# Spectral mixing block: VectorE writes the signed copies of the row spectra, and several waits, reads and taps change places

## The diff under test

VectorE, in place of ScalarE, makes the signed mirrored copies in the D1 units, after ScalarE's copy into `staged`; the write of the rows waits for that copy alone (`rows_staged`). The sums of the middle rows come one post unit earlier on VectorE. Three more taps run early, beside the D2 and A units, one fewer beside the last post units, and the last four taps, which were six spread over T1 0 to 2, all stand ahead of T1 0's other work. The centre taps come after A 1, 3, 5 and 7. A tap waits for the chunk below its rows only where it reads it. SyncE issues the column read of group g + 2 before the write of group g - 1, and TensorE does both D4 0 and D4 1 ahead of E0 0.

```diff
--- before.py
+++ after.py
@@ -24,11 +24,12 @@
 CONV_ROWS = 16
 NCONV = S // CONV_ROWS
 CONV_OPS = len(TAPS) * 2
-CONV_EARLY = {("D2", 1): 4, ("D2", 2): 2, ("D2", 3): 3, ("D2", 4): 5, ("D2", 5): 2, ("D2", 6): 2, ("D2", 7): 2, ("A", 6): 5, ("A", 7): 3}
-CONV_PER_POST = [1, 2] + [1, 3] * 6 + [2, 1]
-ROW_TAPS = [3, 2, 1]
+CONV_EARLY = {("D2", 0): 4, ("D2", 1): 4, ("D2", 2): 2, ("D2", 3): 3, ("D2", 4): 3, ("D2", 5): 2, ("D2", 6): 2, ("D2", 7): 2, ("A", 6): 5, ("A", 7): 4}
+CONV_PER_POST = [1, 2] + [1, 3] * 6 + [1, 1]
+ROW_TAPS = 4
 LEAD_TAPS = {3: 3, 4: 3, 5: 3, 6: 3, 7: 3}
 MIDDLE = NCONV - 1
+LOWEST = sum(t // 3 < 2 for t in TAPS) * 2
 PSLOTS = 3
 NST = 4
 SLOT_FREE = ("G", "G2", "E0", "E1")
@@ -147,7 +148,7 @@
     order += [("D2", 7), ("D3", 6), ("D3", 7)]
     reduce_next(6)
     reduce_next(7)
-    order += [("E0", 0), ("D4", 0), ("D4", 1), ("E1", 0), ("P0", 0), ("P1", 0)]
+    order += [("D4", 0), ("D4", 1), ("E0", 0), ("E1", 0), ("P0", 0), ("P1", 0)]
     for i in range(1, NG):
         order += [("E0", i), ("E1", i)]
         if i + 1 < NG:
@@ -276,6 +277,7 @@
         gram_mm = sem("gram_mm")
         sq_ready = sem("sq_ready")
         im_ready = sem("im_ready")
+        rows_staged = sem("rows_staged")
         z_re = sem("z_re")
         z_fix = sem("z_fix")
         centred = sem("centred")
@@ -397,7 +399,7 @@
 
             def write_rows(g, b, last):
 
-                wait_emptied(sp, ("D1", g), b, last)
+                sp.wait_ge(rows_staged, g + 1 + NG * b)
                 for h in range(2):
                     sp.dma_start(scr1[2 * row_group(g) + h].rearrange("s p c -> p s c"),
                                  staged[S * h:S * (h + 1), g % NST].rearrange("p (s c) -> p s c", s=4)
@@ -451,11 +453,11 @@
                 next_x(3)
                 next_x(4)
                 for g in range(NG):
-                    if g >= 1:
-                        write_columns(g - 1, b, last)
                     if g + 2 < NG:
                         wait_filled(sp, ("D2", g), b, last)
                         read_tiles(cols, columns, g + 2, cols_full)
+                    if g >= 1:
+                        write_columns(g - 1, b, last)
                     if 1 <= g < 4:
                         next_x(g + 4)
                 write_columns(NG - 1, b, last)
@@ -856,16 +858,8 @@
                         if n >= NST:
                             act.wait_ge(written[n % NST], 32 * (n // NST) + WR_PER * b)
                         spec = pslot[:, k, :].rearrange("p (a m c) -> p m a c", a=2, m=2)
-                        nc.scalar.activation(staged[:, n % NST].rearrange("p (m a c) -> p m a c", m=2, a=2), spec, ACT.Copy)
-                        mirror = half_sq[:, i % 2, :].rearrange("p (m c) -> p m c", m=3)
-                        if row_group(i) < NG - 1:
-                            nc.scalar.activation(mirror[:, 0:2, :], spec[:, 1, :, :], ACT.Copy,
-                                                 scale=sign[:, 0:1]).then_inc(emptied[k], 1)
-                        else:
-                            nc.scalar.activation(mirror[0:S, 0:2, :], spec[0:S, 1, :, :], ACT.Copy, scale=sign[0:S, 0:1])
-                            nc.scalar.activation(mirror[S:P, 0, :], spec[S:P, 1, 1, :], ACT.Copy, scale=sign[S:P, 0:1])
-                            nc.scalar.activation(mirror[S:P, 1:3, :], spec[S:P, :, 0, :], ACT.Copy,
-                                                 scale=sign[S:P, 1:2]).then_inc(emptied[k], 1)
+                        nc.scalar.activation(staged[:, n % NST].rearrange("p (m a c) -> p m a c", m=2, a=2), spec,
+                                             ACT.Copy).then_inc(rows_staged, 1)
                         if i == 1:
                             relu(MIDDLE, CONV_OPS * NCONV * b)
                         if i in (2, 3):
@@ -887,9 +881,9 @@
                         if i + 1 < NCH:
                             split_high(i + 1, 1)
                         pad_chunk(i, k)
-                        if i in (2, 4, 6, 7):
+                        if i % 2 == 1:
                             wait_emptied(act, ("A", i), b)
-                            centre({2: 0, 4: 1, 6: 2, 7: 3}[i])
+                            centre(i // 2)
                     elif kind == "D2":
 
                         wait(u)
@@ -967,14 +961,14 @@
                 nc.vector.tensor_tensor(fxl[:, tiles, :], xs[:, k % 2, tiles, :], fxh[:, tiles, :].bitcast(F32),
                                         ALU.subtract).then_inc(x_low, 1)
 
-            def conv_step(n, base, centre_base, chunks=None):
+            def conv_step(n, base, centre_base, below):
+
 
                 j, tap, t = n // CONV_OPS, TAPS[n % CONV_OPS // CT], n % CT
                 if n % CONV_OPS == 0:
                     dve.wait_ge(centred, CT * (j + 1) + centre_base)
-                    if chunks is not None:
-                        c = min(2 * j + 2, NCH - 1)
-                        dve.wait_ge(emptied[c % PSLOTS], c // PSLOTS + 1)
+                if n % CONV_OPS == LOWEST and j < NCONV - 1:
+                    below(2 * j + 2)
                 if n >= CT:
                     dve.wait_ge(tapped, n - CT + 1 + base)
                 nc.vector.scalar_tensor_tensor(out=conv_out(t, j), in0=conv_view(t, j, tap),
@@ -1002,26 +996,32 @@
                 for blk in range(CT):
                     even_sum(blk, b)
 
+            def below_lead(k):
+
+                dve.wait_ge(emptied[k % PSLOTS], k // PSLOTS + 1)
+
             lead = 0
             for k in range(NCH):
                 for half in range(2):
                     split_low(k, half, 2 * k + half + 1)
                 for _ in range(LEAD_TAPS.get(k, 0)):
-                    conv_step(lead, 0, 0, chunks=True)
+                    conv_step(lead, 0, 0, below_lead)
                     lead += 1
             for n in range(lead, CONV_OPS * MIDDLE):
-                conv_step(n, 0, 0, chunks=True)
+                conv_step(n, 0, 0, below_lead)
             middle_rows(0)
-            for n in range(CONV_OPS * MIDDLE, CONV_OPS * NCONV - sum(ROW_TAPS)):
-                conv_step(n, 0, 0, chunks=True)
+            for n in range(CONV_OPS * MIDDLE, CONV_OPS * NCONV - ROW_TAPS):
+                conv_step(n, 0, 0, below_lead)
 
             def batch(b, last):
                 wait = lambda u: wait_filled(dve, u, b, last)
                 count = [0]
-                row_tap = [CONV_OPS * NCONV - sum(ROW_TAPS)]
                 conv_base = CONV_OPS * NCONV * (b + 1)
                 centre_base = CT * NCONV * (b + 1)
                 early = [0]
+
+                def below(k):
+                    wait_emptied(dve, ("A", k), b)
 
                 def step(ins, name=None, wait_for=True):
 
@@ -1048,7 +1048,7 @@
 
                     if not last:
                         for _ in range(CONV_EARLY.get(u, 0)):
-                            conv_step(early[0], conv_base, centre_base)
+                            conv_step(early[0], conv_base, centre_base, below)
                             early[0] += 1
 
                 for u in (order_last if last else order):
@@ -1057,12 +1057,11 @@
                         continue
                     k = slot(u, last)
                     if kind == "T1":
+                        if i == 0:
+                            for n in range(CONV_OPS * NCONV - ROW_TAPS, CONV_OPS * NCONV):
+                                conv_step(n, CONV_OPS * NCONV * b, CT * NCONV * b, below)
                         if i in (1, 2):
                             even_low(i - 1)
-                        if i < len(ROW_TAPS):
-                            for _ in range(ROW_TAPS[i]):
-                                conv_step(row_tap[0], CONV_OPS * NCONV * b, CT * NCONV * b)
-                                row_tap[0] += 1
                         if i == 3:
                             dve.wait_ge(relu_done, NCONV * CT * (b + 1))
                             dve.wait_ge(wrapped, 2 * (b + 1))
@@ -1083,6 +1082,17 @@
                             step(nc.vector.tensor_reduce(tot[:], sums[:], AX_X, ALU.add), "tot")
                             step(nc.vector.tensor_reduce(tsq[:], ssq[:], AX_X, ALU.add), "tsq")
                     elif kind == "D1":
+                        dve.wait_ge(rows_staged, i + 1 + NG * b)
+                        spec = pslot[:, k, :].rearrange("p (a m c) -> p m a c", a=2, m=2)
+                        mirror = half_sq[:, i % 2, :].rearrange("p (m c) -> p m c", m=3)
+                        if row_group(i) < NG - 1:
+                            nc.vector.tensor_scalar(mirror[:, 0:2, :], spec[:, 1, :, :], sign[:, 0:1], None,
+                                                    ALU.mult).then_inc(emptied[k], 1)
+                        else:
+                            nc.vector.tensor_scalar(mirror[0:S, 0:2, :], spec[0:S, 1, :, :], sign[0:S, 0:1], None, ALU.mult)
```

(7 more changed lines are left out.)

## What the kernel has to compute

```python
xr = einsum('bchw,oc->bohw', x, reduce_w) + reduce_b          # 512 -> 256 channels
xr = relu(bn(depthwise_conv3x3(xr, dw_w) + dw_b))
f  = fft2(xr, norm='ortho')                                   # 256 channels x 4096
qn = f.reshape(8 heads, 32, 4096); qn = qn / max(norm(qn), eps)
attn = softmax((einsum('bhcn,bhdn->bhcd', qn, qn) * temperature).real)
out  = ifft2(einsum('bhcd,bhdn->bhcn', attn, f.real)).real
g    = sigmoid(relu(mean(xr) @ gate_w1.T + gate_b1) @ gate_w2.T + gate_b2)
fwm  = ifft2(f * fft2(g * xr)).real                           # = g * ifft2(f * f)
y = einsum('bchw,oc->bohw', concat([out, fwm]), post_w) + post_b + x
```

## Baseline

| | before |
|---|---|
| time, median of 3 | 3595.88 us (3595.2 to 3596.28) |
| profiled execution: time, span | 3597.24 us, 3595.4 us |
| TensorE busy, granted clock | 88%, 0.954 |
| VectorE busy | 76% |
| ScalarE busy | 56% |
| GpSimd busy | 13% |
| chain that ended last | VectorE 45%, TensorE 38%, ScalarE 9%, issue 7%, DMA 1% |

### Its profile

The page is one execution under the profiler, slowest core; times in us unless marked ns, Lnnn a source line. Parts: engine busy times, 40 slices in busy tenths (PEclk is TensorE's granted clock), DMA queues, the critical chain, the costliest instruction groups (busy, mean ns, idle before and its releaser), DMA issues.

```text
span 3595.4 us, 45734 instructions
## 1 busy us (share of the span) xinstructions
PE 3174.6 (88%) x17184; PEld 2326.8 (65%) x17184; DVE 2722.2 (76%) x3305; ACT 2018.8 (56%) x3251; POOL 450.1 (13%) x264
## 2 busy tenths in 40 slices
PE   5598998989989899898998989899898998989979
PEld 4357576675866658576575766758666585665738
DVE  6679686896868878687796868968688786877933
ACT  4554746556465564755647465564655647556452
POOL 0002020020201103011020200202012030110202
PEclk9799999999999999999999999999999999999989
DMA  4256565565655666566565655656556665565656
GB/s 142 84 179 217 182 199 176 180 206 191 208 185 190 185 208 194 187 198 193 173 222 188 196 179 182 205 183 212 175 185 191 207 199 182 190 190 193 198 171 199
DMA packets 539355, 676.38 MB, mean 188 GB/s; under 512 B 46944, under 2 KB 440320, under 8 KB 539136
## 3 DMA queue, kind: packets, MB, share of 16 engines
q1 hardware_dynamic: 539136, 673.46, 59.0%
HBM read 404.90 MB, written 268.44 MB: 187 GB/s over the span
## 4 chain that ended last, share of the span: by engine, by line
DVE 45%; PE 38%; ACT 9%; issue 7%; DMA 1%; SPq 0%; DVEq 0%; ACTq 0%
PE pslot L529 26%; DVE xr L980 25%; DVE xs L1172 7%; PE pslot L725 3%; DVE fxl L967 3%; PE pgram L692 2%; DVE Z L1105 2%; DVE fxl L1158 2%; DVE Z L1107 2%; PE pslot L610 1%; ACT fxh L748 1%; PE pslot L572 1%; ACT staged L859 1%; DVE el L1038 1%; PE pslot L592 1%
## 5 line engine op out<-in xcount | busy, mean ns | idle before, releaser
L980 DVE SCALAR_TENSOR_TENSOR xr<-padded,dw_sb,xr 128x1024 f32<-128x1024 f32 x1024 | 1433.5, 1450 | 1.5
L514 POOL TENSOR_TENSOR xs<-xs,turned 128x512 f32<-128x512 f32 (+1 forms) x256 | 448.8, 1756 | 3136.4 <-ACT turned L836 3115.1
L967 DVE TENSOR_TENSOR fxl<-xs,fxh 128x1024 fp32r<-128x1024 f32 x256 | 307.8, 1222 | 274.1 <-ACT fxh L748 273.9
L748 ACT ACTIVATE fxh<-xs 128x1024 fp32r<-128x1024 f32 x256 | 269.3, 1058 | 347.2 <-PE pslot L529 347.2
L835 ACT ACTIVATE turned<-pslot 128x504 f32<-128x504 f32 (+1 forms) x256 | 148.0, 578 | 543.6 <-PE pslot L529 543.6
L529 PE MATMUL pslot<-fxh,wrh 128*128 128x512 f32 x1024 | 418.2, 408 | 22.9 <-DVE fxl L967 22.8
L1172 DVE SCALAR_TENSOR_TENSOR xs<-pslot,po_b,xs 128x512 f32<-128x512 f32 x512 | 359.2, 742 | 104.2 <-PE pslot L529 104.2
L529 PE MATMUL pslot<-fxh,pwh 128*128 128x512 f32 x1024 | 415.3, 406 | 0.0
L529 PE MATMUL pslot<-fxl,pwh 128*128 128x512 f32 x1024 | 405.4, 396 | 0.0
L529 PE MATMUL pslot<-fxl,wrh 128*128 128x512 f32 x1024 | 405.3, 396 | 0.0
L529 PE MATMUL pslot<-fxh,wrl 128*128 128x512 f32 x1024 | 404.9, 395 | 0.0
(11 more groups left out here) (104 smaller groups left out, 5089.1 us busy)
## 6 DMA issues: line engine op xcount, KB each, us to landing
xs<-in_x SPq DMA_DIRECT2D x128, 1024.0 KB, 7.0
xs<-in_x SPq DMA_DIRECT2D x480, 256.0 KB, 4.0
out_y<-xs SPq DMA_DIRECT2D x480, 256.0 KB, 2.8
rows_to_columns<-staged SPq DMA_DIRECT2D x256, 256.0 KB, 3.7
cols<-rows_to_columns SPq DMA_DIRECT2D x128, 512.0 KB, 4.8
columns_to_rows<-staged SPq DMA_DIRECT2D x128, 512.0 KB, 3.3
pix<-columns_to_rows SPq DMA_DIRECT2D x128, 512.0 KB, 4.8
xs<-in_x SPq DMA_DIRECT2D x32, 192.0 KB, 4.8
```

Source lines behind the costliest of these rows:

```text
L514: nc.gpsimd.tensor_tensor(own, own, turned[:, half, :, 0:S * n], ALU.add).then_inc(even_in[half][i % 2], 1)
L748: nc.scalar.activation(fxh[:, tiles, :], xs[:, k % 2, tiles, :], ACT.Copy).then_inc(x_high, 1)
L967: nc.vector.tensor_tensor(fxl[:, tiles, :], xs[:, k % 2, tiles, :], fxh[:, tiles, :].bitcast(F32), ALU.subtract).then_inc(x_low, 1)
L980: nc.vector.scalar_tensor_tensor(out=conv_out(t, j), in0=conv_view(t, j, tap), scalar=dw_sb[:, t, tap:tap + 1], in1=conv_out(t, j), op0=AL ...
```

## Measured

New time over old: 0.9932, so faster.

| | before | after |
|---|---|---|
| time, median | 3595.54 us (3591.08 to 3596.28, 4 runs) | 3569.85 us (3568.73 to 3572.78, 4 runs) |
| ratio, 95% interval | | 0.9932 (0.9919 to 0.9944) |
| profiled execution: time, span | 3597.24 us, 3595.4 us | 3570.74 us, 3568.6 us |
| TensorE busy, granted clock | 88%, 0.954 | 90%, 0.945 |
| VectorE, ScalarE busy | 76%, 56% | 79%, 54% |

A forecast was written before the change was run, and what follows sets the result against it. TensorE was taken to bound the kernel, standing still once an image; gains of 4.5, 2.5, 1.2, 1 and nearly 1 us, some 10 less 2, made 8 us by 16 images, 128 us: 3465 us, range 3400 to 3545.

The forecast's parts named there:

- D4 in front: TensorE doing both D4 0 and D4 1 ahead of E0 0 was to gain nearly 1 us an image.
- earlier last taps: At T1 4, last taps ahead of other VectorE work and two fewer: 4.5 of its 5.6 us ReLU wait goes.
- less work for ScalarE: Rest of the D1 units: less ScalarE work gives 2.5 us an image, including 2.0 us of T1's mirrored-copy wait.
- one tap fewer ahead of the last residual add: D1 0 waits 4.7 us for the slot VectorE's last residual add empties; one tap fewer gains 1.2 us.
- copies that free slots late: Deduction of 2 us an image: a mirrored copy now queues behind taps and low parts, freeing its slot late.
- ScalarE's limit behind that ReLU: Behind the last rows' ReLU ScalarE is the limit, busy 8.05 and 9.89 of 10 us; TensorE 5.51 and 7.31.
- Fewer taps ahead of Z and reads ahead of writes: D3 waits 4.0 us for Z; fewer taps ahead of it and reads ahead of writes give 1 us an image.
- The rival that was named: VectorE frees D1 slots late, 2 us more at each of three; taps beside D2 delay Z: 3615 us; slower 0.06.

The follow-up runs named there:

- E0: Not a run: in E0 0, a TensorE unit, a product of the final convolution; the change puts D4 0 and D4 1 ahead of it.
- E1: Not a run: in E1 0, a TensorE unit, a product of the final convolution; it takes the slot of D4 0, which the low part frees.

## Afterwards

### Why the prediction was wrong

Names used here: TensorE works through units in a fixed order. A 7 is the last chunk of the next image's reduction, D4 the last transform back, E and P the products of the final convolution. A float32 operand is multiplied as a high part, written by ScalarE, and a low part, written by VectorE. VectorE also makes the taps of the next image's convolution, one by one, between its other work.

The main cause: TensorE now does D4 0 and D4 1 as soon as A 7 ends, but nine convolution taps stand in VectorE's order between the low parts of A 7 and those of D4 0. TensorE reaches E1 0, whose PSUM slot the low part of D4 0 has to free, 2.7 us too soon in every image, and during that wait or just behind it the clock drops to its half level for 6.8 to 10.2 us. With three of those taps made earlier, beside D2 7 where VectorE was idle, and nothing else altered, the kernel took 3462.2 us instead of 3569.9 us, and the stretch from the end of A 7 to the end of P0 0 fell from 21.4 to 14.9 us an image with no half clock in it. These 108 us are four times the measured gain of 26 us. The spans of the two profiles differ by 113 us, of which some 98 us lie in that stretch, 6.5 us in each of 15 images, and most of the rest in the T1 and D1 units (35.8 to 35.0 us an image).

**D4 in front.** It was taken for a gain of nearly 1 us. This is the step that failed, in sign and size: the stretch became 3.5 us longer (17.9 to 21.4 us). The sum priced TensorE's order alone, and did not lay VectorE's taps beside it, although the change put one more tap in that very place. Put alone into the kernel before, beside eight taps, the order made it 27 us slower (3621.2 us, ratio 1.0079). Taken out of the changed kernel, beside nine taps, it gave 51 us back (3518.7 us). With three taps moved the same order is 65 us faster than the old one (3462.2 against 3527.6 us).

Why the old order did not mind: there E0 0 stands idle 1.4 us after A 7 (the profile names no releaser; by the program its slot is A 7's, which ScalarE empties then), and D4 0 starts 4.2 us behind A 7 instead of 0.1 us. So ScalarE's high part of D4 0 is also late, at 7.5 us behind A 7 and not at 4.7 us, which is when nine taps end as well, and TensorE waits 1.0 us for the low parts with nine taps and 0.9 us with six. In the new order the high part is there at 4.7 us and the nine taps still end at 7.5 us. The 2.4 us of waits of the old order are most of what the new one takes away once the taps are gone: 17.7 us in an image without half clock becomes 14.9.

**The clock** was in no term. Set against the kernel before, it is nearly the whole loss of this stretch, 3.3 of 3.5 us: the waits there were 2.5 us an image before and 2.7 after, while the time at the half clock rose from 0.5 to 9.5 us and TensorE's busy time from 15.4 to 18.7 us. Two short waits (1.4 and 1.1 us) had become one of 2.7 us. Set against the kernel with three taps moved, an image with 6.8 us at the half clock took 20.7 us, 5.8 more: 2.7 us are the wait, and 3.1 the clock. Eleven of the fourteen images had 10.2 us at the half clock, of which 1.4 us lie within the wait, and took 21.6 us, with 4.0 us for the clock. The Trainium skill, page "TensorE: Matmul & The Clock Gate", section "HAM oscillation — how this bites in real kernels", reckons the loss as half of the throttled time. By that it would be 3.4 us for 6.8 us, as an estimate, and the trace agrees roughly with 3.1 us; for the 8.9 us outside the wait the same estimate gives 4.4 us, and the trace has 4.0 us. So the wait, with what the clock adds, costs more than twice its own length (6.5 us for 2.7). Removing one tap of the nine left a wait of 1.5 us and 6.6 us at the half clock an image, and still 65 us to win (3526.8 us against 3462.2).

**The T1 and D1 units.** The forecast was that earlier last taps, less work for ScalarE and one tap fewer ahead of the last residual add win 8.2 us an image, less 2 for copies that free slots late: 6.2 us. The stretch won 5.8 us (41.6 to 35.8), but the agreement is in part luck. TensorE's waits fell by 4.0 us (12.1 to 8.1); the other 1.9 us are shorter busy time, as the time at the half clock fell from 14.6 to 9.0 us, and that was in no term. Of the waits, the one for the last ReLU went whole, but it was 5.0 us an image and not the 5.6 reckoned with, since 15.5 us of the 90.3 were a second wait of the first image. D1 0's wait for the residual add fell from 4.6 to 1.4 us, and a new one of 2.1 us stands ahead of T1 1, together 1.1 us less. The waits for signed copies, which were to go, rose from 2.4 to 4.7 us, so the term of 2.5 us for relieving ScalarE, less the 2 us set aside, came out as a loss of 2.3 us in waits. The low busy time of TensorE that was read as ScalarE's limit behind that ReLU (5.51 of 10 us from 1450 on) holds the wait itself, 4.5 us, as the ReLU ends only at 1454.5. With the copies put back on ScalarE and all else kept, T1 and D1 took 37.0 us: the move itself won 1.3 us, 0.4 of it in waits and 0.9 in busy time.

**D2 and D3.** Fewer taps ahead of Z and reads ahead of writes were to give 1 us. The waits for columns nearly went (16.7 us in all before, not among the long ones after), but those for Z stayed (63.6 and 64.8 us), and the reductions wait 39.4 us for low parts, where it was 22.8 us. The stretch became 0.8 us longer, about half of it in waits and half in busy time, with 2.4 us and not 1.5 at the half clock. In the timeline the four new taps beside D2 0 end at 1484.7, ahead of the low parts of A 3, and TensorE then waits 1.2 us for these; that reading was not tried in a run of its own.

The range, 3400 to 3545 us, asked for a gain of at least 51 us and so left little room for a stage that gets worse. The rival that was named, VectorE holding the next unit up with taps, was the right mechanism in the wrong place: it was looked for beside D2 and the D1 slots, at 3615 us, and not where two units of TensorE move ahead of the low parts that release the third. That the kernel with three taps moved took 3462.2 us, next to the forecast of 3465, does not bear the sum out: there D4 in front is worth 3.0 us an image and not 1, and D2 and D3 lose 0.5 us.

### What to carry to other kernels

When one engine's order is changed, lay the order of the engine that releases its next slot beside it, unit by unit: a unit moved forward on TensorE pays only if the work that frees its slot moves too. Small pieces of filler work, as these taps, belong where their engine has a gap in front of it; here the same three taps cost 108 us in one place, and put into 3.8 us of VectorE's idle time a little earlier they lengthened no stretch. When two edits meet in one stretch, run all four combinations, since the order cost 51 us or won 65 us by where the taps stood. A sum of waits alone misses the clock: here the waits behind A 7 hardly changed (2.5 to 2.7 us an image), and the stretch still grew by 3.5 us.

### What was not expected of the hardware

A wait of TensorE of 1.5 to 2.7 us behind the short matmuls of D4 (128 columns) was followed by 6.8 us or more at the half clock in most images: in all fourteen with a wait of 2.7 us, and in ten and eleven of fourteen in the two kernels with one of 1.5 us. In the kernel without the wait, with the same matmuls, no image had any. The other images with the 1.5 us wait had 3.4 us of it or none, although TensorE did the same work in each; no run shows what decides between them. In the old order, with two waits of some 1.4 and 1.0 us in the stretch, two images of fourteen had any half clock in the kernel before, and seven of fourteen in the changed one. Waits of up to 5.1 us in the T1 and D1 units, where a third of the time is at the half clock in any case (14.6 of 41.6 us), stood out less. The clock's share of the loss (3.1 to 4.0 us) was larger than the wait itself (2.7 us).
